# Attention and gated FFN on one core: ten sequences instead of eleven arrive transposed, six pairs turned through memory instead of five

### What is the reference?

```python
x = x + _layernorm(attn(_layernorm(x), Wq, bq, Wk, bk, Wv, bv))     # softmax(Q K^T / sqrt(128)) V
x = x + _layernorm(ffn(_layernorm(x), w_gate, w_up, w_down))        # (silu(x Wg^T) * (x Wu^T)) Wd^T, hidden 384
# _layernorm: (x - mean) / sqrt(var + 1e-5) over the last axis, without gain or bias
```

### What was edited?

- The sixth sequence (number 5) is transposed by TensorE, and ten come transposed, in five groups of two. The group of one sequence is gone, with its two small transfers.
- The second load of transposed x and that of the gate and up weights are issued before the wait for the first row.
- Pair 2 is turned through memory too, so six pairs are. Each pair is now written by one transfer and read by one that puts the blocks in place. The features land in another order on the partitions, so the host permutes the gate and up weights, and the pairs that TensorE transposes are written in that order.
- Smaller ones: TensorE's first transpose waits for its own tile alone; the variance of the last pair's first half is taken ahead of one residual tile; the order of VectorE's list in the seam follows from the above; TensorE waits at its end for a mean square.

```diff
@@ -31,7 +31,7 @@
...
     Q = 32
-    TURNED = 3
+    TURNED = 2
     QK_SCALE = float(D) ** -0.5
@@ -41,8 +41,8 @@
...
     NEAR = NB - xT_in.shape[1]
-    XT_LOADS = [(5, 8), (8, 12), (12, 16)]
-    FAR_GROUPS = [(5, 6), (6, 8), (8, 10), (10, 12), (12, 14), (14, 16)]
+    XT_LOADS = [(6, 8), (8, 12), (12, 16)]
+    FAR_GROUPS = [(6, 8), (8, 10), (10, 12), (12, 14), (14, 16)]
@@ -207,6 +207,7 @@
...
         xn2_turned_ready = sem("xn2_turned_ready")
+        first_tile_ready = sem("first_tile_ready")
         blocks_ready = sem("blocks_ready")
@@ -345,27 +346,25 @@
...
             load_xT(0)
+            load_xT(1)
+            sp.dma_start(wguT_int[:], wguT_in).then_inc(wgu_loaded, 16)
             spread_rstd(0)
             spread_rstd(1)
-            load_xT(1)
-            sp.dma_start(wguT_int[:], wguT_in).then_inc(wgu_loaded, 16)
-            spread_rstd(2)
             load_xT(2)
             sp.dma_start(wdT_int[:], wdT_in).then_inc(wd_loaded, 16)
-            for g in range(3, len(FAR_GROUPS)):
+            for g in range(2, len(FAR_GROUPS)):
                 spread_rstd(g)
             def turn_blocks(m, u):
                 sp.wait_ge(blocks_ready, m - TURNED + 1)
-                row = xn2_rows[m - TURNED]
-                for b in range(P // Q):
-                    sp.dma_start(row.rearrange("(c q) (b e) -> b q c e", q=Q, b=P // Q)[b],
-                                 xn2_blocks[b * Q:(b + 1) * Q, u].rearrange("q c k e -> q c (k e)")).then_inc(blocks_stored, 16)
-                sp.wait_ge(blocks_stored, (m - TURNED + 1) * 64)
+                rows = xn2_rows[m - TURNED]
+                sp.dma_start(rows, xn2_blocks[:, u].rearrange("p c k e -> p (c k e)")).then_inc(blocks_stored, 16)
+                sp.wait_ge(blocks_stored, (m - TURNED + 1) * 16)
                 if m >= TURNED + 2:
                     sp.wait_ge(xn2T_ready, m - 1)
-                sp.dma_start(xn2T_all[:, u], row).then_inc(xn2T_landed[u], 16)
+                sp.dma_start(xn2T_all[:, u].rearrange("d (b f) -> d b f", b=P // Q),
+                             rows.rearrange("(b q) (c f) -> (q c) b f", b=P // Q, c=D // Q)).then_inc(xn2T_landed[u], 16)
             def store(m, u):
@@ -384,10 +383,11 @@
...
-            turn_blocks(TURNED, TURNED % 2)
+            turn_blocks(2, 0)
+            turn_blocks(3, 1)
             for m in range(NM):
-                if m + TURNED + 1 < NM:
-                    turn_blocks(m + TURNED + 1, (m + TURNED + 1) % 2)
+                if m + 4 < NM:
+                    turn_blocks(m + 4, m % 2)
                 store(m, m % 2)
@@ -457,9 +457,6 @@
...
                     pool.wait_ge(means_ready, i + 6)
-                if i == 0:
-                    pool.sem_inc(rstd_ready, 1)
-                    return
                 norms = slice(LN1 if i + 5 < NEAR else LNO, LN2 + 1 if i >= 1 else LN1 + 1)
@@ -791,6 +788,8 @@
...
                                                    rstd_all[:, u, LN1, j:j + 1], ALU.subtract, ALU.mult)
+                    if isinstance(b, int) and b == 0 and j == 0:
+                        last.then_inc(first_tile_ready, 1)
                 if J - 1 in tiles_of_step:
@@ -859,13 +858,13 @@
...
                 row_maxima(i + 1, 1 - u)
-                if i == 0:
-                    normalise1(4, 0, range(0, 1))
-                    score_maxima(1, 1)
-                    normalise1(4, 0, range(1, J))
-                    exponent_bias(1, 1)
-                    stats_far(6)
-                    stats_far(7)
+                if i <= 1:
+                    normalise1(i + 4, u, range(0, 1))
+                    score_maxima(i + 1, 1 - u)
+                    normalise1(i + 4, u, range(1, J))
+                    exponent_bias(i + 1, 1 - u)
+                    for b in ((6, 7), (8,))[i]:
+                        stats_far(b)
                 else:
@@ -886,9 +885,14 @@
...
                 for k in range(FK):
-                    t = bass.ds(m * FK + k, 1)
-                    last = nc.vector.tensor_scalar(xn2[:, m % 3, k:k + 1], x1_sb[:, t, :], neg_mean[:, t], rstd2[:, t],
-                                                   ALU.add, ALU.mult)
+                    t = m * FK + k
+                    to = xn2[:, m % 3, k]
+                    if m < TURNED:
+                        to = to.rearrange("p (q c) -> p c q", q=Q)
+                    else:
+                        to = to.rearrange("p (c q) -> p c q", q=Q)
+                    last = nc.vector.tensor_scalar(to, x1_sb[:, t].rearrange("p (c q) -> p c q", q=Q), neg_mean[:, t:t + 1],
+                                                   rstd2[:, t:t + 1], ALU.add, ALU.mult)
                 last.then_inc(xn2_ready if m < TURNED else xn2_turned_ready, 1)
             def transpose_blocks(m, u):
@@ -897,7 +901,7 @@
...
                 if m >= TURNED + 2:
-                    dve.wait_ge(blocks_stored, (m - 1 - TURNED) * 64)
+                    dve.wait_ge(blocks_stored, (m - 1 - TURNED) * 16)
                 nc.vector.transpose(xn2_blocks[:, u].rearrange("p c k e -> p k c e"),
@@ -943,7 +947,7 @@
...
                             continue
-                        if m == NM - 2 and k == FK - 1:
+                        if m == NM - 2 and k == FK - 2:
                             last_variances(NM - 1, 1 - u, (0,))
@@ -951,13 +955,13 @@
...
             def step_b(m, u):
+                normalise2(m + 2, u)
+                transpose_blocks(m + 2, u)
                 hidden_chunk(m, 0, u, (u * HC + 0) % 2)
...
                 hidden_chunk(m, 2, u, (u * HC + 2) % 2)
-                normalise2(m + 3, 1 - u)
-                transpose_blocks(m + 3, 1 - u)
             def centre_weights():
@@ -1001,8 +1005,9 @@
...
                 means1(4, 0)
-                stats_far(5)
-                means_far(5)
+                stats1(5, 1)
+                dve.wait_ge(st1_done, 6)
+                means1(5, 1)
             def seam():
@@ -1019,13 +1024,14 @@
...
                 residual1(A_END - 2, 1)
-                normalise2(3, 1)
-                transpose_blocks(3, 1)
+                normalise2(2, 0)
+                transpose_blocks(2, 0)
                 hidden_chunk(0, 0, 0, 0)
...
                 hidden_chunk(0, 2, 0, 0)
-                normalise2(2, 0)
+                normalise2(3, 1)
+                transpose_blocks(3, 1)
@@ -1033,8 +1039,6 @@
...
                 hidden_chunk(1, 2, 1, 1)
-                normalise2(4, 0)
-                transpose_blocks(4, 0)
@@ -1079,10 +1083,14 @@
...
                     return
-                pe.wait_ge(xn_ready, b + 1)
                 if b >= 1:
+                    pe.wait_ge(xn_ready, b + 1)
                     pe.wait_ge(xnT_ready, b)
+                else:
+                    pe.wait_ge(first_tile_ready, 1)
                 for j in range(J):
+                    if b == 0 and j == 1:
+                        pe.wait_ge(xn_ready, 1)
                     last = nc.tensor.transpose(bank_t[:, j * P:(j + 1) * P], xn[:, u, j], ident[:])
@@ -1238,12 +1246,14 @@
...
                 run_phase_b(pe, partial(step_b, exact_hi=True))
+
+                pe.wait_ge(ms_y_ready, parts_before(NM - 1) + 1)
             with pe.Else():
...
-_NEAR = 5
+_NEAR = 6
 def kernel(**inputs):
@@ -1260,15 +1270,16 @@
...
     w_down = np.asarray(inputs["L0_ffn_w_down"])
-    given["L0_ffn_w_gate_upT"] = np.stack([np.asarray(inputs["L0_ffn_w_gate"]).T, np.asarray(inputs["L0_ffn_w_up"]).T], 1)
+    gate_up = np.stack([np.asarray(inputs["L0_ffn_w_gate"]).T, np.asarray(inputs["L0_ffn_w_up"]).T], 1)
+    given["L0_ffn_w_gate_upT"] = gate_up.reshape(-1, 32, *gate_up.shape[1:]).swapaxes(0, 1).reshape(gate_up.shape)
     given["L0_ffn_w_downT"] = w_down.T.reshape(-1, 128, w_down.shape[0]).transpose(1, 0, 2)
...
     shape = x.shape
-    args.append(nc.dram_tensor("rstd_rows", (6, 2 * shape[1]), mybir.dt.float32, kind="Internal").ap())
-    args.append(nc.dram_tensor("xn2_rows", (5, 128, 512), mybir.dt.float32, kind="Internal").ap())
+    args.append(nc.dram_tensor("rstd_rows", (5, 2 * shape[1]), mybir.dt.float32, kind="Internal").ap())
+    args.append(nc.dram_tensor("xn2_rows", (6, 128, 512), mybir.dt.float32, kind="Internal").ap())
     args.append(nc.dram_tensor("out_x", shape, mybir.dt.float32, kind="ExternalOutput").ap())
```

### Where does the old version spend its time?

One profiled execution on the slowest core, in us unless ns is written; L12 is line 12 of the kernel. 1 busy time (PEld: TensorE's weight loads), 2 busy tenths in 40 slices (PEclk: granted clock), 3 DMA queues, 4 the chain that ended last, 5 costly groups with the idle time before them and its releaser, 6 DMA issues.

```text
span 113.7 us, 2467 instructions
## 1 busy us (share of the span) xinstructions
PE 104.5 (92%) x691; PEld 93.2 (82%) x691; DVE 89.4 (79%) x287; ACT 84.5 (74%) x320; POOL 57.3 (50%) x125
## 2 busy tenths in 40 slices
PE   6979999996999999999999999999999999999900
PEld 6868799995788999999997768898989898989900
DVE  0798995738789899899989989989999964737360
ACT  5533787994889999898989999867676757586510
POOL 4373656360887869554336118852433323342860
PEclk9999999999999999999999999999999999999999
DMA  2897005487582320320000033033536342502241
GB/s 87 269 337 253 3 0 41 21 136 274 49 297 22 81 80 13 49 46 3 6 0 0 0 92 92 6 81 108 157 103 190 106 138 66 169 3 90 98 137 53
DMA packets 10846, 10.67 MB, mean 94 GB/s; under 512 B 1872, under 2 KB 9040, under 8 KB 10832
## 3 DMA queue, kind: packets, MB, share of 16 engines
q1 hardware_dynamic: 10544, 10.24, 34.1%
q10 hardware_dynamic: 288, 0.26, 0.7%
HBM read 7.08 MB, written 3.42 MB: 92 GB/s over the span
## 4 chain that ended last, share of the span: by engine, by line
PE 33%; DMA 23%; DVE 17%; ACT 7%; POOL 7%; issue 6%; SPq 4%; POOLq 0%; DVEq 0%; ACTq 0%
DMA rstd_rows<-rstd_far 7%; DMA rstd_bc<-rstd_rows 7%; PE bank_o L1140 6%; DVE xn L890 6%; DMA xn_rows<-xn_blocks 4%; SPq L363 4%; PE bank_k L1116 4%; PE bank_q L1097 3%; PE bank_v L1103 3%; PE bank_p L1129 3%; DVE xn_blocks L901 3%; DMA xn2T_all<-xn_rows 2%; PE bank_p L1195 2%; DMA x_sb<-in_L_attn_x 2%; POOL rs_y L483 2%
## 5 line engine op out<-in xcount | busy, mean ns | idle before, releaser
L465 POOL TENSOR_TENSOR rstd_all<-var_all,minus_half 128x4 f32<-128x4 f32 (+1 forms) x23 | 21.8, 949 | 6.8 <-ACT square_o L537 2.9
L1140 PE MATMUL bank_o<-cv,pT 128*128 128x129 f32 x128 | 17.9, 282 | 0.5 <-ACT pT L575 0.4
L1140 PEld LDWEIGHTS bank_o<-cv,pT 128*128 128x128 f32 x128 | 15.5, 191 | 1.5 <-ACT pT L575 1.5
L548 ACT ACTIVATE square_x<-x_sb,neg_mean 128x128 f32<-128x128 f32 x32 | 12.5, 401 | 0.0
L1195 PEld LDWEIGHTS bank_o<-wdT,hid 128*128 128x128 f32 x96 | 11.8, 191 | 0.6
L486 POOL TENSOR_TENSOR y_out<-y_out,x_sb 128x256 f32<-128x256 f32 x6 | 4.4, 729 | 15.5 <-ACT y_out L618 15.5
L1195 PE MATMUL bank_o<-wdT,hid 128*128 128x128 f32 x96 | 11.8, 275 | 0.0
L575 ACT ACTIVATE pT<-bank_p 128x512 f32<-128x512 f32 x16 | 9.6, 598 | 2.4 <-PE bank_p L1129 2.4
L1097 PE MATMUL bank_q<-xnT,wqk_bias 128*128 128x256 f32 x32 | 9.9, 390 | 1.2 <-DVE xnT L809 0.9
L1195 PEld LDWEIGHTS bank_p<-wdT,hid 128*128 128x128 f32 x84 | 10.4, 192 | 0.5
L919 DVE SCALAR_TENSOR_TENSOR hid<-silu_g,bank_k 128x512 f32<-128x512 f32 x12 | 8.2, 685 | 3.1 <-ACT silu_g L627 3.0
(11 more groups left out here) (131 smaller groups left out, 273.2 us busy)
## 6 DMA issues: line engine op xcount, KB each, us to landing
x_sb<-in_L_attn_x SPq DMA_DIRECT2D x3, 512.0 KB, 6.2
out_x<-y_out SPq DMA_DIRECT2D x6, 256.0 KB, 2.6
rstd_bc<-rstd_rows SPq DMA_DIRECT2D x5, 256.0 KB, 4.2
xn_rows<-xn_blocks SPq DMA_DIRECT2D x20, 64.0 KB, 1.8
xn2T_all<-xn_rows SPq DMA_DIRECT2D x5, 256.0 KB, 2.7
xT_sb<-in_L_attn_xT SPq DMA_DIRECT2D x2, 512.0 KB, 5.5
xT_sb<-in_L_attn_xT SPq DMA_DIRECT2D x1, 384.0 KB, 7.5
wguT_int<-in_L_ffn_w_gate_upT SPq DMA_DIRECT2D x1, 384.0 KB, 6.3
```

The source lines that it names most:

```text
L465: nc.gpsimd.tensor_tensor(rstd, var, minus_half[:, 0:var.shape[1]], ALU.pow).then_inc(rstd_ready, 1)
L548: last = nc.scalar.activation(square_x[:, u, j:j + 1], x1_sb[:, t, :], ACT.Square, bias=neg_mean[:, t], accum_out=ssq_x[:, u, j:j + 1])
L1140: last = nc.tensor.matmul(bank_o[u][:, j * (D + 1):(j + 1) * (D + 1)], pT[:, u, t, j * P:(j + 1) * P], cv[:, u, t, 1:D + 2], start=(t == 0 ...
```

### How long did it take before?

| | before |
|---|---|
| median of 3 runs | 116.86 us |
| profiled execution: time, span of the core | 115.46 us, 113.7 us |
| TensorE matmul busy | 104.5 us (92%), 691 instructions |
| VectorE busy | 89.4 us (79%), 287 instructions |
| ScalarE busy | 84.5 us (74%), 320 instructions |
| GpSimd busy | 57.3 us (50%), 125 instructions |
| TensorE idle before the projection of sequence 6, waiting for VectorE's scaling | 0.9 us |
| VectorE idle before that scaling, waiting for the row read back | 2.3 us |

### Did it help?

New time over old: 0.960, so faster.

The changed kernel takes 111.78 us (median of 4 runs, 111.66 to 112.03) against 116.56 us (4 runs, 115.51 to 117.06) for the kernel before: a ratio of 0.960, 95% interval 0.953 to 0.968. That is 4.8 us less. Medians in this document are over all runs, while ratios leave out the few runs that fell in a slower state of the chip, so the two can differ by a few tenths of a microsecond.

The account below looks back on a forecast made before the run. TensorE was taken to bound the middle and end, with one large disturbance in the attention part. Gains of 2.2 (rows), 0.25 (transposes) and 0.25 (tail) summed to 2.7 us, giving 114.2 us, range 113.3 to 116.0.

Parts of the forecast that it names:

- the largest term: Attention part: moving the loads and dropping the one-sequence group recovers 2.2 of the 2.4 us lost.
- the row of sequences 8 and 9: Attention part: its write takes 5.33 us because the xT and weight loads are issued just ahead; the first group's took 2.52.
- where it acts: The one large disturbance, in the attention part, starting with 0.91 us of TensorE idle time as sequence 6 awaits its row.
- The row of sequence 6: Attention part: dropping the one-sequence group, whose two transfers stood in front, brings this row about three microseconds sooner.
- The loss of 2.4 us: Attention part: four steps from the projection at 22.55 to that at 37.58 take 15.03 us; an undisturbed step takes 3.15.
- the turn: Pairs turned by one write and one read: saves latency TensorE doesn't feel; dropping pair 2's four transposes counts, 0.50 us.
- Sequence 5's two added transposes: TensorE: two transposes added for sequence 5 against four dropped for pair 2, a net gain of 0.25 us.
- The danger named as strongest: Pair 2 lands late and VectorE's turn with strided reads stalls TensorE over 3 us: about 117.6 us; slower by over 1%: 0.06.
- A variance ahead of one residual tile: Tail: taking the variance ahead of one residual tile gains 0.35 us at most, perhaps 0.25.

### Why the prediction missed

**The steps that failed.** The prediction added up 2.7 us and the kernel gained 4.8. Two of its terms account for the 2.1 us that were missing: the wait added at TensorE's end stood in the sum at nothing and measured 1.2 us, and the largest term, 2.2 us for the rows of phase A, was too small by about 1 us. (Against the 114.2 us forecast the kernel is 2.4 us quicker; 0.3 of that is the kernel before, whose median was 116.86 us when the forecast was made and 116.56 with a fourth run.)

**The main cause.** Most of the gain, 2.9 of 4.8 us, comes from dropping the group of one sequence. With that alone done to the kernel before, it took 114.24 us for 117.22 (ratio 0.975, 0.970 to 0.980). The group's two small transfers did not hold back the start of the next row's write: the write of the row of sequences 6 and 7 left at 17.24 in the kernel before and at 17.09 in the changed one. But behind the small group's read its issue took 1.97 us instead of 0.33, so its read left 1.65 us later. That read then took 4.9 us to land, with two loads issued right behind it; with those loads moved ahead of the rows it took 3.5, and in the changed kernel 3.2. VectorE waited 2.35 us for it, and from there on each engine was late for the next. VectorE's scaling of sequence 5 also stood ahead of the means of later sequences, and the write of the row of sequences 8 and 9 left 0.8 us later (23.17 for 22.35).

The second cause, 1.2 us, is the wait that TensorE got at its end: it alone took the kernel before from 117.27 to 115.84 us (ratio 0.990), and without it the changed kernel took 113.28 where one with it took 112.10 on the same chip. With 0.4 us from the seam and 0.26 from the tail's order, both read from traces, that makes 4.8.

**Right: where it acts.** The prediction put the gain in phase A, at the projection of sequence 6. TensorE's 0.91 us of idle time there is gone, and from the projection of sequence 5 to that of sequence 15 the two profiles differ by 2.28 us, for 2.2 forecast. The row of sequence 6 was to come about three microseconds sooner; it landed at 22.7 for 26.1, half of it by the shorter issue and half by the shorter read. (The loss of 2.4 us that it started from was 0.16 too large: its start was taken from the timeline and its end from the chain, which places the same projection at 37.58 where the timeline has 37.42.)

**Right: the turn.** It said that TensorE doesn't feel the latency of the turned pairs and counted only the transposes that go. With the old turn put back the changed kernel took 112.35 us, and the seam was 0.4 us longer (7.26 for 6.87). Sequence 5's two added transposes cost 0.16 us; the net gain was near the 0.25 forecast. The danger named as strongest, that pair 2 lands too late, didn't come: ScalarE's copy of it started at 67.62 and its chunk at 70.21, with no wait.

**Right: the tail.** A variance ahead of one residual tile was to give 0.25 us; the stretch from the last 24 matmuls to the issue of the last store is 0.26 shorter.

**Missed: the wait at TensorE's end.** The prediction's sum has no term for it. It measured 1.2 us, half of what the forecast fell short by. In all four profiled kernels that have the wait the last store lands in 1.6 to 1.8 us, and in all four that lack it in 2.9 to 3.8. In the latter a packet of instructions moves while the store is under way. It follows TensorE: in each of the four without the wait it moves 3.4 us behind the start of TensorE's last six matmuls, and in the four with it 4.3 to 4.6 us behind. The trace doesn't name the engine that it is fetched for. The Trainium skill, page "Runtime: NRT & Kernel Launch", section "Instruction fetch mechanics", says that branching "breaks sequential prefetch": a taken branch to a target outside the pages at hand forces a DMA fetch of the target page. TensorE's list does end with a branch over the other half of an If, behind the added wait, and the packet keeps its 3.4 us from TensorE's last matmuls where no wait stands between, so the trace agrees; that the branch starts this fetch no run shows by itself.

**Missed: the size of the largest term.** The prediction read a loss of 2.4 us from the profile, and took it off the median. But the profiled execution, at 115.46 us, was as quick as the quickest timed run of the kernel before (115.51 to 117.06), and the loss is not of one size: in a profiled execution of the kernel before with only TensorE's wait added, at 116.47 us, it was 3.9. That kernel's median was 115.84, so I estimate a loss of about 3.9 - 0.6 = 3.3 us in a typical run. One group less gave 2.9 us by the medians, where the profile had 2.3 to give, less 0.16 for the transposes. The difference of the profiled times is 3.7 us, that of the medians 4.8. The runs of the changed kernel, which waits for no row, span 0.4 us; those of before span 1.5. That the missing 1.1 us is this loss is argued from these spreads: there is no trace of a typical run of exactly the kernel before.

**Wrong: the reason for part of the gain.** The prediction held that the row of sequences 8 and 9, whose write took 5.33 us behind the loads of xT and the weights, was a cause of its own. With the loads put back, the changed kernel's write of that row took 3.9 us for 1.4, and its time was 112.10 us at a ratio of 0.960, the same as with the loads early. With the loads early and the small group kept, the kernel gained 1.3 us (ratio 0.989). So the loads do slow the row, but they cost time only where the rows are late already: in the kernel before, by lengthening the read of the row of sequences 6 and 7 (4.9 us for 3.5) as well as that write.

### What carries over to other kernels?

Where small transfers are chained behind each other on one queue (write, wait, read, next write), read the issue times of the whole chain and not only the transfer that the wait names: one group less at the head gave 2.9 us here, moving two loads out of the way 1.3. When the stalls in a profile come from transfers, compare its time with the median before using its waits as the gain: the same phase A lost 2.3 us in one profiled execution and 3.9 in another. And look behind the last computation as well: what else moves while the last store is under way can cost a microsecond, and a harmless looking wait on another engine can move it.

### What did the runs show of the hardware?

A single packet of instructions, 0.02 MB, took 13.2% of 16 engines for half a microsecond in the kernel before, which is 0.132 x 16 x 0.5 = 1.06 us of one engine, and 1.65 us in the changed kernel without the wait (20.6%). The last store's 144 packets landed 1.1 us late in the first and 2.0 late in the second, where the last 9 of them moved 1.5 to 2 us after the rest. That these were the packets of the engine that carried the instructions fits both numbers but isn't shown. The Trainium skill, page "DMA: Bandwidth & Descriptors", section "Queues, rings and completion order", says that each engine takes turns between its queues a whole packet at a time; the trace agrees with that as far as it shows, by the store that lands 1.1 us late around one packet of 1.06 us.

The issue of a small write right behind the read that spreads a row over 128 partitions took 1.80 to 1.97 us in all three profiled kernels that keep the one-sequence group; in the others no such write follows a read so closely, and each took 0.34 us or less. Other issues can be as slow: in one of the three the load of the weights, second behind such a read, took 1.72 us. What SyncE waited for stays open: no run took the possible reasons apart.
